# The last block's first low-rank product and first gate and up product, issued earlier

## The diff under test

The low-rank product of the last block's first 512 tokens becomes the filler of step 31, in bank 7 in place of bank 2; its high part is written by ScalarE in that step ahead of the copies of the transposed probabilities, its low part by VectorE at the step's end. The first gate and up product of the last block is issued behind the last attention step, ahead of the two output products, and left out of the block's own loop.

```diff
@@ FFN
-                         needs=None, ahead=None, ahead_lo=None):
+                         needs=None, ahead=None, ahead_lo=None, begun=False):
+                self.begun = begun
@@ low_rank (what ScalarE and VectorE do in the block's own loop)
-                return {0: [(self.z0, 0, FIRST_Z)],
+                return {0: [] if self.begun else [(self.z0, 0, FIRST_Z)],
@@ tensor
-                    if i < 2 * M:
+                    if i < 2 * M and not (self.begun and i == 0):
                         if self.layer and m == 0:
                             pe.wait_ge(pz_lo, self.z0 + k + 1)
                         self.tensor_gate_up(pe, k, m)
@@
-            def tensor_first(self, pe):
+            def tensor_first(self, pe, to):
                 pe.wait_ge(ln_done, self.ln0 + 4)
                 self.needs[0].ready(pe, 0)
-                self.tensor_low_rank(pe, 0, bank[FIRST_Z])
-
-            def vector_first(self, dve):
-                self.low_rank_lo(dve, self.z0, 0, FIRST_Z)
+                self.tensor_low_rank(pe, 0, to)
+
+            def tensor_begin(self, pe):
+
+                self.needs[0].ready(pe, self.needs[1])
+                pe.wait_ge(pz_lo, self.z0 + 1)
+                self.tensor_gate_up(pe, 0, 0)
+
+            def vector_first(self, dve, b):
+                self.low_rank_lo(dve, self.z0, 0, b)
@@ fill_of
             if n >= QUADS:
                 return None
+            if n == QUADS - 1:
+                return ("first", b, 0)
@@ fill_released
             if kind == "proj":
                 eng.wait_ge(b_biased, 6 * b + i + 1)
+            elif kind == "first":
+                eng.wait_ge(pz_lo, ffn1b.z0 + 1)
@@ b_tensor
             pe.wait_ge(b_min, 4 * QUADS)
-            ffn1b.tensor_first(pe)
+            ffn1b.tensor_begin(pe)
             fill_released(pe, ("out", BATCH - 1, 0))
             b_tensor_out(pe, BATCH - 1, 0, bank[FILL])
             b_tensor_out(pe, BATCH - 1, 1, bank[SCORE[3]])
@@ b_tensor_step
                 fill_released(pe, (kind, b, i))
-                if kind == "proj":
+                if kind == "first":
+                    ffn1b.tensor_first(pe, bank[FILL])
+                elif kind == "proj":
                     b_tensor_project(pe, b, i)
@@ b_scalar_step
+            if n == QUADS - 1:
+                ffn1b.low_rank_hi(act, ffn1b.z0, 0, FILL)
             if here:
                 b_pt_copy(act, n, 0)
                 b_pt_copy(act, n, 1)
@@ b_vector
             for n in range(STEPS1):
                 b_vector_step(dve, n)
-            ffn1b.vector_first(dve)
             b_vector_added(dve, BATCH - 1, 0, bank[FILL])
@@ b_vector_step (at its end)
+            if n == QUADS - 1:
+                ffn1b.vector_first(dve, FILL)
```

More of the change, by code:

```diff
@@ L797, in first_low_rank @@
             pe.wait_ge(f_mul, ffn0b.m0 + 2 * M0 - 1)
-            ffn1a.tensor_first(pe)
+            ffn1a.tensor_first(pe, bank[FIRST_Z])
         ffn0a = FFN(0, WF0, h0, 0, 4, 0, 0, True, lot(st_f0a, WF0, FIRST),
@@ L802, in program @@
         ffn0b = FFN(0, W, h0, 16, 4, X2, 1, False, (), lot(st_f1a, WF1, range(F1_CHUNKS)),
-                    (st_tail, len(TAIL) - 1), first_low_rank, lambda dve: ffn1a.vector_first(dve))
+                    (st_tail, len(TAIL) - 1), first_low_rank, lambda dve: ffn1a.vector_first(dve, FIRST_Z))
         ffn1a = FFN(1, WF1, h1, 24, 2, X3, 2, False, (), lot(st_a1, W, range(A1_CHUNKS)),
                     (st_f1a, F1_CHUNKS - 1))
-        ffn1b = FFN(1, W, h1, 40, 0, X5, 4, False, (), (), (st_f1b, F1_CHUNKS - 1))
+        ffn1b = FFN(1, W, h1, 40, 0, X5, 4, False, (), (), (st_f1b, F1_CHUNKS - 1),
+                    begun=True)
         a_proj = sem("a_proj")
```

## The computation

```python
x = x + 0.5 * _L0_ffn_ref(_layernorm(x, axis=-1), ...)
x = x + _L0_attn_ref(_layernorm(x, axis=-1), ...)
x = x + 0.5 * _L0_ffn_ref(_layernorm(x, axis=-1), ...)
x = x + 0.5 * _L1_ffn_ref(_layernorm(x, axis=-1), ...)
x = x + _L1_attn_ref(_layernorm(x, axis=-1), ...)
x = x + 0.5 * _L1_ffn_ref(_layernorm(x, axis=-1), ...)
```

```python
P = jnp.einsum('bsh,hr->bsr', x, U1)          # 512 -> 128
H = jnp.einsum('bsr,rf->bsf', P, V1) + b1     # 128 -> 2 * 1376
gate, up = (H[..., :INTER], H[..., INTER:])
act = jax.nn.silu(gate) * up
Z = jnp.einsum('bsi,ir->bsr', act, U2)        # 1376 -> 128
out = jnp.einsum('bsr,rh->bsh', Z, V2) + b2   # 128 -> 512
```

## Where the time went without the edit

| | |
|---|---|
| Time, median of three runs | 1828.55 us (1826.43 to 1830.91) |
| Profiled execution, its own time | 1826.44 us |
| Its span | 1824.7 us |
| Mean granted TensorE clock | 0.994 |
| TensorE matmul busy | 1745.2 us (96%) |
| VectorE busy | 1110.3 us (61%) |
| ScalarE busy | 1084.2 us (59%) |
| GpSimd busy | 929.4 us (51%) |

### Its profile

The page is one execution under the profiler, slowest core; times in us unless marked ns, Lnnn a source line. Parts: engine busy times, 40 slices in busy tenths (PEclk is TensorE's granted clock), DMA queues, the critical chain, the costliest instruction groups (busy, mean ns, idle before and its releaser), DMA issues.

```text
span 1824.7 us, 32143 instructions
## 1 busy us (share of the span) xinstructions
PE 1745.2 (96%) x11088; PEld 1517.0 (83%) x11088; DVE 1110.3 (61%) x3318; ACT 1084.2 (59%) x3075; POOL 929.4 (51%) x1170
## 2 busy tenths in 40 slices
PE   7989999999999999999999999999999988899788
PEld 6779999999998998999899999899887766666566
DVE  6665465456456546545654654564656777777657
ACT  3355566566557656656755655665553454777954
POOL 5555445555445555545555445555523355678740
PEclk9999999999999999999999999999999999999999
DMA  4300011012002001101200210120011121000001
GB/s 150 109 20 7 19 59 36 1 47 64 1 18 70 25 1 59 53 1 30 64 18 7 70 35 1 35 70 7 18 58 41 41 69 36 2 2 19 25 7 47
DMA packets 35424, 65.78 MB, mean 36 GB/s; under 512 B 4032, under 2 KB 4672, under 8 KB 35264
## 3 DMA queue, kind: packets, MB, share of 16 engines
q1 hardware_dynamic: 35264, 63.73, 11.2%
HBM read 61.62 MB, written 2.10 MB: 35 GB/s over the span
## 4 chain that ended last, share of the span: by engine, by line
PE 74%; ACT 7%; DVE 7%; issue 6%; POOL 5%; DMA 0%; POOLq 0%; SPq 0%; DVEq 0%; ACTq 0%
PE bank L362 58%; PE bank L1037 6%; PE bank L1024 4%; PE bank L1039 3%; ACT s L1151 2%; POOL s L1900 2%; ACT s L1655 1%; PE bank L1598 1%; PE bank L1569 1%; POOL h L774 1%; DVE h L709 1%; PE bank L1585 1%; DVE work L1256 1%; POOL rstd L327 1%; ACT pt L1648 1%
## 5 line engine op out<-in xcount | busy, mean ns | idle before, releaser
L362 PE MATMUL bank<-W,oT 128*128 128x512 f32 x1632 | 430.5, 400 | 0.0
L1362 POOL TENSOR_TENSOR qk<-work,qk 128x512 fp32r<-128x512 f32 (+1 forms) x160 | 192.9, 1205 | 429.8 <-ACT qk L1142 429.8
L362 PEld LDWEIGHTS bank<-W,oT 128*128 128x128 f32 x1632 | 288.7, 189 | 47.7
L1158 ACT COPY pt<-bank 128x384 f32<-128x384 f32 x256 | 122.0, 477 | 323.9 <-PE bank L1024 323.3
L1354 POOL TENSOR_TENSOR work<-work,table 128x512 f32<-128x512 f32 (+1 forms) x160 | 191.3, 1196 | 134.2 <-ACT work L1137 134.2
L1151 ACT ACTIVATE s<-s,neg_max 128x128 f32<-128x128 f32 (+1 forms) x512 | 227.6, 445 | 50.2 <-DVE neg_max L1270 49.0
L362 PE MATMUL bank<-W,xnA 128*128 128x320 f32 (+1 forms) x1056 | 187.3, 334 | 4.0 <-DVE xnA L347 3.4
L362 PEld LDWEIGHTS bank<-W,xnA 128*128 128x128 f32 x1056 | 167.2, 188 | 18.0 <-DVE xnA L347 4.6
L1247 DVE TENSOR_TENSOR work<-bank,table 128x512 f32<-128x512 f32 (+1 forms) x160 | 101.9, 637 | 129.1 <-ACT work L1137 129.1
L362 PE MATMUL bank<-qk 128*128 128x256 f32 (+1 forms) x768 | 166.0, 351 | 0.9 <-POOL qk L1362 0.9
L1290 DVE COPY lvv<-bank 128x320 f32<-128x320 f32 x128 | 62.8, 491 | 169.9 <-PE bank L362 169.5
(11 more groups left out here) (106 smaller groups left out, 3502.6 us busy)
## 6 DMA issues: line engine op xcount, KB each, us to landing
raw<-in_weights SPq DMA_DIRECT2D x215, 256.0 KB, 2.7
x<-in_x SPq DMA_DIRECT2D x8, 256.0 KB, 4.9
out<-x SPq DMA_DIRECT2D x8, 256.0 KB, 2.3
row<-in_bias_rows SPq DMA_DIRECT2D x5, 256.0 KB, 2.7
table<-in_constants SPq DMA_DIRECT2D x4, 240.0 KB, 3.2
b_qk<-in_bias_rows SPq DMA_DIRECT2D x1, 512.0 KB, 4.5
b_val<-in_bias_rows SPq DMA_DIRECT2D x1, 256.0 KB, 3.0
table<-in_constants SPq DMA_DIRECT2D x1, 66.0 KB, 2.3
```

Source lines behind the costliest of these rows:

```text
L362: last = nc.tensor.matmul(out_ap, lhs(i), rhs(j), start=start and k == 0, stop=stop and k == 2)
L1158: nc.scalar.copy(pt0[:, k, :], bank[PT][:, 0:3 * P]).then_inc(a_pt, 1)
L1362: nc.gpsimd.tensor_tensor(lo, work[:, 2 + s, st.columns(what)], hi.bitcast(F32), ALU.subtract).then_inc(a_rope_lo, 1)
```

## On the chip

About level: a run takes 0.16% less time than it did.

The changed kernel took 1827.06 us (median of 17 runs, 1822.4 to 1829.05) against 1829.0 us before (17 runs, 1826.43 to 1831.44). The ratio is 0.9984 with a 95% interval of 0.9977 to 0.9992: faster by 0.16%, or by 2.9 us with 1.5 to 4.2 us possible. The ratio is estimated from all runs of both kernels; the two medians alone lie 1.94 us apart, a quotient of 0.9989. The profiled execution spans 1820.9 us, 3.8 us less than before.

The account below looks back on a forecast made before the run. TensorE was taken to bound the kernel where the change acts. Output products 1.9 us earlier (3.85 - 1.52 - 0.4), 2.7 us with VectorE's 0.79 us wait gone, plus 0.2 us clock: 2.9 us gain, 1825.6 us, between 1822.8 and 1828.6.

Parts of the forecast that it names:

- Low-rank product out of the tail: Behind the last weighing, the low-rank product running alone on the path was to leave it, taking out 3.85 us.
- Gate product into it: The first gate and up product was to come into the tail ahead of the output products, for 1.52 us.
- Later start of the last weighing: In step 31, twelve matmuls of 2.98 us overrun the 1.70 us gap by 1.3 us; after later waits, 0.4 us charged.
- VectorE's wait behind the output products: VectorE's idle 0.79 us until the first gate was through its activation was to go, with the gate long done.
- Clock kept up by the fuller step: Around the tail, granted clock 0.87 before; keeping it up could return 0.65 us on the last weighing, counted as 0.2 us.
- The gate product covers the copy and the subtraction that the output products wait for: In the tail, the 1.52 us gate product was to run during the copy and subtraction ahead of the output products.
- What follows only shifts: After the tail, work paced by TensorE and by layer norms hanging on VectorE's steps should simply shift.
- A slower outcome, the lower clock lying over the output products: Longer low-rank copy wait on ScalarE holds last transposes; output products' 5.3 us cost 4.0 us more, net loss 1.1 us.
- The runs scatter by more than the gain: Earlier runs of the whole kernel differ by 4.5 us among themselves, more than the predicted gain of 2.9 us.

## Afterwards

### Why the prediction was right, and where a size was off

**What made the kernel faster.** The last block's first low-rank product left the path between the last weighing of the attention and the two output products, and went into a gap of 1.70 us that TensorE had anyway in the last full attention step (step 31). With this product alone moved the kernel took 1824.5 us against 1828.04 us, a ratio of 0.9985 (0.9976 to 0.9993), as much as with both parts (0.9984, 0.9977 to 0.9992), and in the trace it brought 1.66 us of the 1.92 us that both brought at equal clock. (The ratios are estimated from all runs of both kernels and are not quotients of the medians.)

**The gain was to be 2.9 us, and 1825.6 us the time.** Measured were 1827.06 us, inside the range of 1822.8 to 1828.6, and a ratio that stands for 2.9 us (1.5 to 4.2); the medians lie 1.94 us apart, and a repeat of the changed kernel (11 runs, 1825.57 us, beside 33 runs of the kernel before, 1828.04 us) gave 0.9989 (0.9980 to 0.9998), or 2.0 us. Between traces at the same clock the change is worth 1.92 us, 10.76 us less 8.84 us from the last weighing to VectorE's first product. That lies inside both intervals but is a third less than forecast. The agreement of the middle value with the sum is in part luck and no proof of its terms. They come out as follows; the last column is taken from start to start in a second trace of each kernel, where TensorE had its full clock in this stretch:

| Term of the sum | forecast | at full clock |
|---|---|---|
| Low-rank product out of the tail | 3.85 us | 2.85 us |
| Gate product into it | -1.52 us | -1.50 us |
| Later start of the last weighing | -0.4 us | 0.0 us |
| VectorE's wait behind the output products | 0.79 us | 0.58 us |
| Clock kept up by the fuller step | 0.2 us | none shown |
| Sum | 2.9 us | 1.9 us |

**The mis-sized term: 3.85 us for the low-rank product.** It was read from the one trace at hand, in which TensorE was granted 0.50 of its clock from the last weighing into this product. The prediction charged the same twelve matmuls 2.98 us where they go in and credited 3.85 us where they go out, and so took 0.85 us of lower clock for a part of the gain. Of four traces with the same unfilled gap (the kernel before three times, and the kernel with the gate product alone moved) only that one shows it; in the others the twelve matmuls took 3.01, 3.06 and 3.02 us. The stretch of 12.24 us in that trace is 10.76 us plus about 1.5 us of lower clock.

**The filler overruns its gap of 1.70 us by 1.3 us, and the later waits take up most of it.** Right in kind, and they took up all of it. The weighing right behind the filler came 0.98 us later than without it (9.37 us after the start of the preceding output product, against 8.39), and the last weighing no later at all. With the twelve matmuls added to the kernel before and their result left unread, the last weighing came 13.18 us after the start of that output product, as without them (13.18 us), and the ratio was 0.9994 (0.9985 to 1.0003). What releases the last transposes is GpSimd's normalisation, which ended 11.82 us after the start of that output product with the filler in place and 11.83 us without it.

**The gate product covers the copy and the subtraction that the output products wait for, and takes VectorE's wait away.** Right, and worth little. Left in its old place it gave way to a hole of 1.03 us, where the product costs 1.50 us, so the output products start 0.4 us later with it; VectorE's earlier start gives 0.66 us back, and 0.26 us remain, in the traces; the times of the two kernels do not resolve it. By itself it is a loss: with the low-rank product left in the tail and the gate product behind it, TensorE waited 1.45 us for the low-rank result and the kernel took 1.0015 (1.0006 to 1.0024) of the time before. Of VectorE's 0.79 us, 0.23 us stay, a wait for its own last addition.

**The fuller step might keep the clock up.** Not shown. All four traces with the filler have a fast tail, but so have three of the four without it. How often the tail is slow in either kernel is open; four traces of each can't tell one in four from none. The times do not ask for such a gain either, though their intervals would leave room for one: beside the 2.9 us of the first comparison stand the 2.0 us of the repeat. Runs for which the same clock is listed, to 0.001 over the whole run, point the same way. At 0.993 the repeat averaged 1826.55 us (6 runs) and the kernel before 1828.43 us (11 runs); at 0.994 it was 1824.36 us (4 runs) and 1826.22 us (10 runs), 1.9 us apart both times. This is coarse, since one step of the listed clock goes with 2.2 us here.

**What follows only shifts.** Right: from VectorE's first product to the end it is 64.25 to 64.54 us in all eight traces (three of the kernel before, two of the changed one, three of the kernels with a part of the change).

**A slower outcome, the lower clock lying over the output products** (1829.7 us), did not come in any trace; they took 5.60 to 5.69 us throughout, even behind 1.03 us of idle time.

**The runs scatter by more than the gain.** Right: in eight traces the last weighing starts between 1747.37 and 1752.15 us, before anything of the change can matter, except the filler, which cost nothing. Hence the 17 runs of each kernel for an interval of 0.15%.

### What to carry to other kernels

Work for the next stage can be free in a gap of the pacing engine even when it is longer than the gap, as 3.0 us in a gap of 1.7 us were here, if a later wait is set by another engine whose input was issued earlier: compare the end of that engine's work with and without the filler. Work pulled in front of something else delays it by what the work is longer than the hole that it fills (0.4 us here), and brings back only what its old place gets shorter (0.66 us here, not the 1.50 us of the product); look at both before counting it as a gain. And before a stretch of a few microseconds goes into a sum, look at the granted clock of just that stretch, and at a second trace: at 0.50 for part of it, a product of 3.0 us reads as 3.85.

### What the runs showed of the hardware

The lower clock falls in other places in each execution of the same kernel. A weighing of sixteen matmuls that takes 0.86 us took 1.51 us at 1570.52, 1703.87 and 1748.21 us in the first trace of the kernel before, and at 1567.28, 1574.10 and 1707.47 us in its third (and 1.28 us at 1727.45); in the first trace of the changed kernel it was only the one at 1716.74 us. All these came behind idle gaps of TensorE of 0.74 to 2.60 us, but the same gap of 2.60 us was followed by 1.51 us in the kernel before (1703.87) and by 0.86 us in the changed one (1703.46). The Trainium skill, in the page "TensorE: Matmul & The Clock Gate", section "What's actually happening", says that the activity window behind the clock is free-running and does not reset when a kernel starts, and that this is why the point of the change to the higher clock varies. The traces agree in that the place varies; none of them shows the window itself.
